# Attention stacks in DRAM with groups side by side, read in two halves, projection one step sooner

## The edit

The columns of the projection weights are ordered by digit (the 8 dimensions of a head), group and head instead of group, head and digit. In DRAM the stacks are `(query or key, 96 rows, group, token)`, so two groups of one row are 2 KB side by side; `kblk` is `(row, head in group, group, token)`. The stacks are read by halves of two groups: five DMAs for each half, in pieces of 2 KB in place of 1 KB, each half with a semaphore of its own and its own wait for the shifted products; the score matmul of step 0 waits for the first half, that of step 8 for the second. Projection goes from step 3 to 2, its rounding from 4 to 3, its remainder from 5 to 4; the second transposition of the heads goes from step 2 to 3, and what follows it one or two steps later.

```diff
...
         gate_rows = nc.dram_tensor("gate_rows", (4 * B, D), F32, kind="Internal").ap()
-        stacks = nc.dram_tensor("stacks", (2 * H * 3, DK, S), F32, kind="Internal").ap()
+        stacks = nc.dram_tensor("stacks", (2, M_ROW, HG, S), F32, kind="Internal").ap()
...
         T["norm"] = {"stats": sb("stats", [P, TB * SB, 6]), "mv": sb("mv", [P, TB * SB, 2]), "veps": sb("veps", [P, 8]),
...
             T["qs"] = [hold(f"qs{i}", [P, HG, S], F32R) for i in range(2)]
-            T["kblk"] = [hold(f"kblk{i}", [P, HG, HB, S], F32R) for i in range(2)]
+            T["kblk"] = [hold(f"kblk{i}", [P, HB, HG, S], F32R) for i in range(2)]
             T["vaug"] = [hold(f"vaug{i}", [P, TB * H * QUAD + QUAD // 2]) for i in range(2)]
...
             prepare(nc, T, A, loads, sems)
...
             return w.rearrange("p (f i a) k -> p a f i k", i=HB, a=2)[:, a]
+
+        def by_digit(w, a):
+
+            return w.rearrange("p (d f a i) -> p a d f i", i=HB, d=DK, a=2)[:, a]
+
+        def by_head(w, a):
+
+            return w.rearrange("p (f i a) d -> p a d f i", i=HB, a=2)[:, a]
...
         raw = tmp("raw", [P, 4, B])
...
                     for j, w in enumerate((wq, wk)):
-                        nc.scalar.activation(by_group(T["wqk_hi"][:, j, :].rearrange("p (h k) -> p h k", k=DK), a), by_row(w[:, :, :], a),
-                                             ACT.Copy).then_inc(s["whi"], 1)
+                        nc.scalar.activation(by_digit(T["wqk_hi"][:, j, :], a), by_head(w[:, :, :], a), ACT.Copy).then_inc(s["whi"], 1)
                 for a in range(2):
...
                 dve.wait_ge(s["rows"], 16)
-                nc.vector.tensor_copy(T["kblk"][0][M_ROW:P, :, :, :], T["rows"][M_ROW:P, :, :].unsqueeze(3).to_broadcast([P - M_ROW, HG, HB, S])
+                nc.vector.tensor_copy(T["kblk"][0][M_ROW:P, :, :, :], T["rows"][M_ROW:P, :, :].unsqueeze(3).to_broadcast([P - M_ROW, HB, HG, S])
                                       ).then_inc(s["blocks"], 1)
...
                     for j, w in enumerate((wq, wk)):
-                        hi, lo = (by_group(T[name][:, j, :].rearrange("p (h k) -> p h k", k=DK), a) for name in ("wqk_hi", "wqk_lo"))
-                        nc.vector.tensor_tensor(lo, by_row(w[:, :, :], a), hi.bitcast(F32), ALU.subtract).then_inc(s["wlo"], 1)
+                        hi, lo = (by_digit(T[name][:, j, :], a) for name in ("wqk_hi", "wqk_lo"))
+                        nc.vector.tensor_tensor(lo, by_head(w[:, :, :], a), hi.bitcast(F32), ALU.subtract).then_inc(s["wlo"], 1)
                 dve.wait_ge(s["x"], 16)
...
                 dve.wait_ge(s["mod_ps"], 1)
...
         s = sems("a", [c + "_" + n for c in "nf" for n in NORM_SEMS] +
-                 ["ht_ps", "ht", "ht_hi", "ht_lo", "v_ps", "v", "qk_ps", "qk_hi", "qk_lo", "stack_out", "stack", "max",
+                 ["ht_ps", "ht", "ht_hi", "ht_lo", "v_ps", "v", "qk_ps", "qk_hi", "qk_lo", "stack_out", "stack0", "stack1", "max",
                   "s_ps", "nm_hi", "nm", "mt_ps", "mt", "st_ps", "pt", "pv", "us", "ut_ps", "rec", "o",
...
-                    need(sp, s["stack"], STACK_IN * b)
-                    rows = stacks[:, :, :].rearrange("(k h c) d s -> k c h d s", k=2, c=3)
+                    for half in range(2):
+                        need(sp, s[f"stack{half}"], STACK_IN * b)
+                    rows = stacks[:, :, :, :].rearrange("k (i c d) g s -> k c (d g) i s", i=HB, c=3)
                     for kind, c, name in ((0, 0, "qk_hi"), (1, 0, "qk_hi"), (0, 2, "qk_hi"), (1, 1, "qk_hi"), (0, 1, "qk_lo"), (1, 2, "qk_lo")):
...
-                def read_stacks(b, par):
-
-                    sp.wait_ge(s["stack_out"], STACK_OUT * (b + 1))
-                    need(sp, s["st_ps"], 16 * (b - 1))
-                    rows = stacks[:, :, :].rearrange("(k g i c) d s -> k i (c d) g s", k=2, g=HG, i=HB)
+                def read_stacks(b, half, par):
+
+                    if half == 0:
+                        sp.wait_ge(s["stack_out"], STACK_OUT * (b + 1))
+                    need(sp, s["st_ps"], 16 * (b - 2) + HALF * (half + 1))
+                    g = slice(2 * half, 2 * half + 2)
                     for i in range(HB):
-                        sp.dma_start(kblk[par][i * STACK:(i + 1) * STACK, :, i, :].bitcast(F32), rows[1, i]).then_inc(s["stack"], 16)
-                    sp.dma_start(qs[par][0:M_ROW, :, :].bitcast(F32),
-                                 stacks[0:3 * H, :, :].rearrange("(g n) d s -> (n d) g s", g=HG)).then_inc(s["stack"], 16)
+                        r = slice(i * STACK, (i + 1) * STACK)
+                        sp.dma_start(kblk[par][r, i, g, :].bitcast(F32), stacks[1, r, g, :]).then_inc(s[f"stack{half}"], 16)
+                    sp.dma_start(qs[par][0:M_ROW, g, :].bitcast(F32), stacks[0, :, g, :]).then_inc(s[f"stack{half}"], 16)
...
                     rows = gate_rows[B * site:B * (site + 1), :].rearrange("(a b) d -> a b d", a=1)
...
                         write_stacks(b + 1)
-                        read_stacks(b + 1, 1 - par)
+                        for half in range(2):
+                            read_stacks(b + 1, half, 1 - par)
                 write_stacks(0)
-                read_stacks(0, 0)
+                for half in range(2):
+                    read_stacks(0, half, 0)
                 sp.dma_start(gate_rows, T["g_rows"][:, :]).then_inc(loads["rows"], 16)
...
                     sp.dma_start(dst[:, :], A[name]).then_inc(loads["weights"], 16)
...
                             output(b - 2, 0)
-                        if tail and k == 3:
+                        if nxt and k == 4:
+                            low(b + 1)
+                        if tail and k == 5:
                             output(b - 2, 1)
-                        if nxt and k == 5:
-                            low(b + 1)
                         if front and k == 6:
...
                         if nxt2 and k == 8:
...
                 norm_vector_apply(nc, dve, s, "n", tiles(1), N, 1)
-                nc.vector.tensor_copy(kblk[1][M_ROW:P, :, :, :], T["rows"][M_ROW:P, :, :].unsqueeze(3).to_broadcast([P - M_ROW, HG, HB, S])
+                nc.vector.tensor_copy(kblk[1][M_ROW:P, :, :, :], T["rows"][M_ROW:P, :, :].unsqueeze(3).to_broadcast([P - M_ROW, HB, HG, S])
                                       ).then_inc(s["blocks"], 1)
...
                             maxima(b - 1, 1, 1 - par)
-                        if nxt and k == 4:
+                        if nxt and k == 3:
                             high(b + 1)
...
                             products(b - 1, 0)
-                        if tail and k == 7:
+                        if tail and k == 8:
                             act.wait_ge(s["ot_ps"], b - 1)
...
                             nc.scalar.activation(ots[:, :], mb[:, 0:S], ACT.Copy).then_inc(s["ots"], 1)
...
                     g, qt, ip = STEPS[k]
+                    if k % HALF == 0:
+                        pe.wait_ge(s[f"stack{k // HALF}"], STACK_IN * (b + 1))
                     if k == 0:
-                        pe.wait_ge(s["stack"], STACK_IN * (b + 1))
                         if isinstance(b, int) and b == 1:
...
                         pe.wait_ge(s["max"], 16 * b + k - 1)
-                    nc.tensor.matmul(ring[k % 2][:, :, :].rearrange("p a n -> p (a n)"), qs[par][0:M_ROW, g, qt * P:(qt + 1) * P],
-                                     kblk[par][0:M_ROW, g, 2 * ip:2 * ip + 2, :].rearrange("p a n -> p (a n)"),
+                    nc.tensor.matmul(ring[k % 2][:, :, :], qs[par][0:M_ROW, g, qt * P:(qt + 1) * P],
+                                     kblk[par][0:M_ROW, 2 * ip:2 * ip + 2, g, :],
                                      start=True, stop=True).then_inc(s["s_ps"], 1)
...
                 def maxima(b, half, nxt2):
...
                     for a in range(2):
-                        last = nc.tensor.matmul(st[k % 2][:, a, :], kblk[par][:, g, 2 * ip + a, nt * P:(nt + 1) * P], qs[par][:, g, :],
+                        last = nc.tensor.matmul(st[k % 2][:, a, :], kblk[par][:, 2 * ip + a, g, nt * P:(nt + 1) * P], qs[par][:, g, :],
                                                 start=True, stop=True)
...
                             maxima(b - 1, 1, nxt)
-                        if tail and k == 2:
+                        if nxt and k == 2:
+                            project(b + 1)
+                        if tail and k == 3:
                             heads(b - 2, 1)
-                        if nxt and k == 3:
-                            project(b + 1)
                         if front and k == 5:
                             values(b, par)
-                        if tail and k == 6:
+                        if tail and k == 7:
                             outputs_transposed(b - 2)
...
                             maxima(b, 0, nxt2)
```

More of the change, by code:

```diff
@@ L43, in row_constants @@
 def row_constants():
-    rows = np.zeros((P, HG, HB), np.float32)
+    rows = np.zeros((P, HB, HG), np.float32)
```

(4 more changed lines are left out.)

## The program it belongs to

```python
h = _layernorm(x) * (1 + ca) + sa
Q = jnp.einsum('bsd,hdk->hbsk', h, W_query)
K = jnp.einsum('bsd,hdk->hbsk', h, W_key)
V = jnp.einsum('bsd,hdv->hbsv', h, W_val)
attn = jax.nn.softmax(norm * jnp.einsum('hbqk,hbnk->hbqn', Q, K), axis=-1)
heads = jnp.einsum('hbqn,hbnv->hbqv', attn, V)
x = x + ga * jnp.einsum('hbqv,hve->bqe', heads, W_out)
```

## Where the time went without the edit

| | |
|---|---|
| time, median of 3 | 633.62 us (630.82 to 635.31) |
| the profiled execution | 636.39 us, span 634.6 us |
| PE busy | 519.4 us (82%) |
| PE weight loads | 409.7 us (65%) |
| DVE busy | 400.2 us (63%) |
| ACT busy | 298.4 us (47%) |
| POOL busy | 150.5 us (24%) |
| DMA | 34077 packets, 22.16 MB |
| score matmuls | 128, 64.5 us |
| maxima | 128, 86.2 us |

### Its profile

The page is one execution under the profiler, slowest core; times in us unless marked ns, Lnnn a source line. Parts: engine busy times, 40 slices in busy tenths (PEclk is TensorE's granted clock), DMA queues, the critical chain, the costliest instruction groups (busy, mean ns, idle before and its releaser), DMA issues. The chain is left out here.

```text
span 634.6 us, 9376 instructions
## 1 busy us (share of the span) xinstructions
PE 519.4 (82%) x3098; PEld 409.7 (65%) x3098; DVE 400.2 (63%) x1065; ACT 298.4 (47%) x513; POOL 150.5 (24%) x171
## 2 busy tenths in 40 slices
PE   2348889899986579889999999768736899999985
PEld 2235667666654458678777788456625788888874
DVE  7437877788777466786976867346633565555541
ACT  1106666667675335547446554322302344555452
POOL 4411110100000026454554556502111111111000
PEclk9999998999999589999999999668956899999999
DMA  9363333233221000000000000000000000000002
GB/s 205 91 179 85 97 100 99 64 88 95 56 78 56 18 0 2 0 0 2 0 2 2 0 1 2 0 1 0 2 0 1 0 2 1 0 0 2 2 7 60
DMA packets 34077, 22.16 MB, mean 35 GB/s; under 512 B 12699, under 2 KB 32757, under 8 KB 34037
## 3 DMA queue, kind: packets, MB, share of 16 engines
q1 hardware_dynamic: 27266, 21.45, 12.4%
q10 hardware_dynamic: 6770, 0.21, 0.6%
HBM read 14.29 MB, written 7.36 MB: 34 GB/s over the span
## 5 line engine op out<-in xcount | busy, mean ns | idle before, releaser
L587 DVE TENSOR_REDUCE a_mx<-a_ring 128x2 f32<-128x512 f32 x128 | 86.2, 686 | 36.2 <-PE a_ring L739 36.1
L954 POOL TENSOR_TENSOR e_aw_lo<-e_aw,e_aw_hi 128x512 fp32r<-128x512 f32 x68 | 88.4, 1307 | 67.7 <-ACT e_aw_hi L1105 67.6
L642 ACT ACTIVATE a_pt<-a_st 128x512 f32<-128x512 f32 x128 | 74.8, 596 | 39.4 <-PE a_st L762 38.4
L739 PE MATMUL a_ring<-a_kblk,a_qs 96*128 96x512 f32 x128 | 64.5, 510 | 21.4 <-DMA a_qs<-stacks 18.5
L1032 DVE TENSOR_TENSOR e_su<-e_sg,e_u 128x512 f32<-128x512 f32 x68 | 46.5, 684 | 37.8 <-PE e_u L1163 23.0
L1100 ACT ACTIVATE e_sg<-e_g 128x512 f32<-128x512 f32 x68 | 40.4, 594 | 52.4 <-PE e_g L1163 52.2
L762 PE MATMUL a_st<-a_qs,a_kblk 128*128 128x256 f32 x256 | 55.8, 300 | 1.2 <-ACT a_qs L634 1.2
L1105 ACT ACTIVATE e_aw_hi<-e_aw 128x512 fp32r<-128x512 f32 x68 | 42.4, 627 | 26.0 <-DVE e_aw L1041 24.4
L762 PEld LDWEIGHTS a_st<-a_qs,a_kblk 128*128 128x128 f32 x256 | 47.7, 196 | 10.3 <-ACT a_qs L634 3.4
L739 PEld LDWEIGHTS a_ring<-a_kblk,a_qs 96*128 96x128 f32 x128 | 25.9, 204 | 40.2 <-DVE a_mx L587 16.9
L1041 DVE TENSOR_TENSOR e_aw<-e_su,e_w 128x512 f32<-128x512 f32 x64 | 43.9, 688 | 8.2 <-POOL e_aw_lo L954 1.5
(11 more groups left out here) (318 smaller groups left out, 1173.7 us busy)
## 6 DMA issues: line engine op xcount, KB each, us to landing
stacks<-a_qk_hi SPq DMA_DIRECT2D x32, 128.0 KB, 2.4
a_kblk<-stacks SPq DMA_DIRECT2D x32, 96.0 KB
a_qs<-stacks SPq DMA_DIRECT2D x8, 384.0 KB
stacks<-a_qk_lo SPq DMA_DIRECT2D x16, 128.0 KB, 2.4
out_dram<-x SPq DMA_DIRECT2D x1, 896.0 KB, 4.6
p_wmod<-in_L_wmod_dram SPq DMA_DIRECT2D x2, 384.0 KB
wln_b<-n_L_ffn_expert_gate_dram SPq DMA_DIRECT2D x1, 512.0 KB, 11.0
raw<-n_L_ffn_expert_gate_dram SPq DMA_DIRECT2D x1, 512.0 KB, 9.0
```

Of the source, the lines that this page charges most:

```text
L587: nc.vector.tensor_reduce(mx[:, qt, g, 2 * ip:2 * ip + 2], ring[k % 2][:, :, :], AX.X, ALU.max).then_inc(s["max"], 1)
L642: nc.scalar.activation(pt[:, g % 2, nt, 2 * ip:2 * ip + 2, :], st[k % 2][:, :, :], ACT.Exp, scale=ATTN_SCALE).then_inc(s["pt"], 1)
L739: nc.tensor.matmul(ring[k % 2][:, :, :].rearrange("p a n -> p (a n)"), qs[par][0:M_ROW, g, qt * P:(qt + 1) * P], kblk[par][0:M_ROW, g, 2 * ...
L954: nc.gpsimd.tensor_tensor(aw_lo[:, n % HL, :], aw[:, n % AW, :], aw_hi[:, n % HL, :].bitcast(F32), ALU.subtract).then_inc(s["aw_lo"], 1)
```

## A guess before measuring

TensorE was taken as the fullest engine, stopping at every batch boundary for stacks. Boundary waits 8.7 us plus 1.5 at the start, 10 at most, less 1.5 for other waits: 633.6 - 8.5 = 625 us, range 618 to 631.

## Measured

Faster: a run takes 1.3% less time than it did.

| | before | after |
|---|---|---|
| time, median of 20 runs each | 636.29 us (630.82 to 641.89) | 627.80 us (625.28 to 636.78) |
| ratio, 95% interval | | 0.9865 (0.9844 to 0.9886) |
| the profiled execution | 636.39 us, span 634.6 | 628.36 us, span 626.6 |
| PE busy | 519.4 us | 522.7 us |
| DVE busy | 400.2 us | 400.8 us |

A forecast was written before the change was run, and what follows sets the result against it.

The forecast's parts named there:

- The boundary waits vanish: At batch boundaries: about 3 us shorter chain exceeds the mean wait of 1.2 us, so all seven boundary waits go.
- The estimate of 1.5 to 2 us for half the bytes: Reads at a batch boundary: half the bytes, in 192 pieces of 2 KB, before the first matmul save 1.5 to 2 us.
- 8.7 us of waits give 8.7 us: At the seven batch boundaries after the start: removing their waits, about 1.2 us each, saves their full sum, 8.7 us.
- 1.5 us aside for such waits: Across attention: 1.5 us taken off the gain, since TensorE, already busy 16.5 of 18 us, will meet other waits.
- The start gives 1.5 us: Wait before the first score matmul of attention: 1.5 us of its 9.8 us saved.
- The sooner projection and the later shifted product bring the reads forward: Chain before a boundary: projection, rounding, remainder one step sooner, 1.1 us; first half not awaiting last shifted product, at most 0.4.
- The transposes that moved go to steps with the same work: Inside a window: moved transposes meet equal work, and matmul, reduction and exponential counts don't change; no gain or loss counted.
- The clock: Attention stages: clock 0.91 in one, 1.00 in others; whether the lapse follows from the wait left open, nothing counted.
- The rival on the other side: Batch boundaries: writes land 3 us later, projection delays score matmuls, each wait grows 1 us: 641 us; slower by over 1% 0.08.

## Review

### Why the prediction came out right, and which of its steps did not

The prediction was 625 us from 633.6, 8.5 us less, by removing the waits for the stacks at the batch boundaries; measured were 627.8 from 636.3, also 8.5 us less, ratio 0.9865. The main cause is that a batch window of TensorE, from step 1 to step 1 of the next, fell from about 18.2 to 16.65 us, in two parts, which by the runs are worth 0.7 and 0.6% of the time (the first after what it loses at the start): the boundary, step 15 to step 1 of the next window, fell from 3.96 to 2.96 us, which the prediction had, and the inside of the window from 14.23 to 13.69, which it put at nothing. That the sum came out to the tenth is luck. In the profiled pair the last score matmul comes 8.8 us sooner: 1.3 us from the first one's earlier start, less 2.7 lost in the first window, 6.2 gained at the six boundaries behind it and 4.0 inside the windows, of which 1.1 is one window's lower clock.

**The boundary waits vanish: right.** With only the first half of the stacks' bytes ahead of a window's first score matmul, no boundary but the first has a wait for them in any kernel that reads by halves, and the boundary takes 2.96 us in place of 3.96. Read whole again (in rows of 4 KB, behind the old condition) the waits came back at five of seven boundaries, 0.55 to 1.58 us, and the ratio was 0.9887. The time alone does not tell that kernel from the kernel after, whose interval overlaps; the waits do. With the steps moved and nothing else the ratio was 0.9937 (0.9905 to 0.997), with the halves and the new layout on top 0.9865 (0.9844 to 0.9886). That halves bring it and pieces don't is shown: with halves in 1 KB pieces the kernel took 0.9845 of before, and at the start, from the last issue to the matmul, whole reads took 3.98 us in 1 KB and 4.10 us in 4 KB rows, halves 2.32 us in 1 KB and in 2 KB. The estimate of 1.5 to 2 us for half the bytes was right, at 1.7. The Trainium skill, "DMA: Bandwidth & Descriptors", section Specifications, has 512 B as the smallest transfer for line rate. The runs agree as far as they go, since 1, 2 and 4 KB, all above it, land alike.

**8.7 us of waits give 8.7 us: wrong by a third.** Summed over all seven boundaries, step 15 to step 1 went from 26.8 to 21.2 us, 5.6 us. Of the 3.1 us that are missing, 1.4 are waits one instruction on: at five boundaries the first shifted product of a window waits 0.15 to 0.34 us for an exponential of ScalarE (kernel after, timeline):

```profile
90.46 0.48 PE L751 MATMUL a_ring<-a_kblk,a_qs 96*128 96x512 f32 x1
...
90.65 1.77 ACT L653 ACTIVATE a_pt<-a_st 128x512 f32<-128x512 f32 x3
...
91.28 0.50 PE L774 MATMUL a_st<-a_qs,a_kblk 128*128 128x256 f32 x2 [0.33 <-ACT a_pt L653]
```

The prediction had set 1.5 us aside for such waits, and that size was right. The other 1.7 us are the first boundary: it had lost a wait of 1.09 us and yet grew from 3.39 to 4.04 us, since its matmuls ran at a lower clock, as the next part shows.

**The start gives 1.5 us: right where it was looked for, and paid back.** The wait before the first score matmul fell by 2.0 us, from 9.83 to 7.85. From there to step 1 of the second window it takes 20.9 us, where every kernel with whole reads takes 18.2 to 18.6 and every one with halves 20.9 to 21.6. Wait and first window together lost 0.7 us (20.89 + 7.85 against 18.19 + 9.83). Two things stand in that stretch, a stall and a lower clock.

SyncE now issues ten reads in place of five, 2 us more, before the loads behind them; the gate rows that GpSimd waits for are issued at 44.62 in place of 42.27, and land 4.9 us later in place of 3.9. GpSimd's product `wo_b` then starts at 49.70 in place of 46.33, the layer norm of the third batch stands behind it on the same engine, and TensorE waits for that. The kernel after:

```profile
49.70 2.37 POOL L419 TENSOR_TENSOR wo_b<-wo_b,wo 128x1024 f32<-128x1024 f32 x1 [16.86 <-DMA wo_b<-gate_rows]
...
52.30 0.69 POOL L66 TENSOR_TENSOR rstd<-veps,neg_half 128x2 f32<-128x2 f32 x1
...
53.11 0.60 DVE L73 TENSOR_SCALAR h<-x,mv,rstd 128x128 f32<-128x128 f32 x2 [2.06 <-POOL rstd L66]
...
53.77 0.69 PE L719 MATMUL a_ma<-ident,h 128*128 128x128 f32 x2 [1.31 <-DVE h L73]
```

The stall is 1.31 us and so only 0.2 us more than the wait for the reads that stood in this stretch before. The rest, about 2.4 us, is that the same matmuls take longer. The sixteen products of the first boundary, in the kernel after:

```profile
57.56 1.94 PE L786 MATMUL a_u<-a_pt,a_vaug 128*32 128x256 f32 x16
```

before:

```profile
56.98 1.07 PE L774 MATMUL a_u<-a_pt,a_vaug 128*32 128x256 f32 x16
```

and the same products in the kernel with whole reads in 4 KB rows, at a place where the granted clock is 0.50:

```profile
159.17 1.94 PE L783 MATMUL a_u<-a_pt,a_vaug 128*32 128x256 f32 x16
```

So the first window runs at the lower of the two clock levels (1.2 in place of 2.4 GHz). The profile's clock column has 1.00 there, but the traces hold no clock record ahead of a rise to 1.00, which comes at 54.2 us in the kernel before and at 60.0 in the kernel after. It comes at 59.5 to 62.4 in all five kernels with halves, each of which has the stall, 1.0 to 1.9 us long, and at 54.2 to 56.1 in all three with whole reads, none of which has it. That the later rise follows from the stall is not shown; no run removed it alone.

**The sooner projection and the later shifted product bring the reads forward: the sizes were wrong, and it wasn't needed.** The prediction had 1.1 us for the projection and at most 0.4 us for the condition on the last shifted product. In the kernel before the reads were released by that product, which ends at 86.44 where the read issues at 86.52:

```profile
86.04 0.40 PE L762 MATMUL a_st<-a_qs,a_kblk 128*128 128x256 f32 x2
```

Its queue's waits (who for whom, total us, times, longest) say the same, six times the product and three times the writes, one of the three at the start:

```profile
SPq L306 <- PE a_st L762: 14.5, 6, 2.6
...
SPq L440 <- DMA stacks<-a_qk_lo: 4.0, 3, 2.0
```

Counted from step 1, the first read issued 10.4 us on before, 9.8 with the steps moved alone (the window's own gain), 9.4 with the new condition and the old steps, and 8.5 with both. So the condition was worth 1.0 us and more, and not 0.4 at most; the projection 0.9 with the new condition, and with the old one only what the window itself got shorter. None of this is seen in the time: with halves behind the old condition the kernel took 0.9854 of before, the same as after.

**"The transposes that moved go to steps with the same work": the step that failed most, and to the good side.** The prediction put the moved steps at nothing, apart from the reads. The sooner projection pays inside the window. It fills the time in which the shifted product of step 3 waits for the maxima: steps 1 to 15 take 13.7 us in place of 14.2. With the steps moved alone, and everything else as before, the ratio was 0.9937 (0.9905 to 0.997), 4 us; with everything but the steps, 0.9929 (0.9898 to 0.996). The two add to the whole 0.9865. With the rounding and the remainder put back and the projection left where it is, steps 1 to 5 kept their 4.25 us (4.7 before), so the gain is in TensorE's order; that the kernel took 0.9918 came from VectorE, where the remainder then stood ahead of the maxima that the score matmul of step 8 waits for.

**The clock.** The prediction read TensorE as busy for 15.7 to 16.5 us of each 18; its own rows have 17.1 in the middle stretch, the one with clock 0.91. The granted clock there is 0.50, the lower level, from 95.1 to 98.6 us, right behind the longest boundary wait, 1.96 us. That window is 1.1 us longer for it between steps 1 and 15, of the 8 us between the profiled pair. None of the kernels with halves has such a stretch in its windows with scores behind the first; the one with whole reads in 4 KB rows has one, at 158.5 to 161.9 us, right behind its longest boundary wait, 1.58 us. But boundary waits of 1.73 us (before) and 1.77 us (the steps moved alone) had none behind them, so the runs don't settle whether the wait brings it on. The rival on the other side, later writes and 641 us, didn't come: the writes, now 96 KB apart for neighbouring heads, land in 2.1 us after their issue, before in 2.4.

### What to carry to other kernels

A wait is worth its size only down to the next wait behind it: here 5.6 of 8.7 us came back, and 1.4 of the rest went to a wait one instruction on. Look at what the next instruction needs. When work is moved within a software pipeline, look at the engine's own order at its new and old place: a projection placed between a copy's start and its first use gained 0.5 us in each window, while the reads that it hastened gained no time; and a subtraction placed ahead of a reduction that TensorE waits for cost 0.6 us again. Splitting a transfer into halves pays where the consumer needs only the first, but every further issue takes 0.4 us of the queue from the loads behind it. At the start the 2.0 us that the halves won were lost again, in a first window 2.7 us longer, with a stall behind such a late load and with the clock's rise 5.8 us later.

### What the runs showed of the hardware

Between 1 and 4 KB the size of the pieces did not matter for these reads: at the start of attention 384 KB had landed 2.32 us after the end of the last issue in 1 KB and in 2 KB pieces, 768 KB after 3.98 us in 1 KB and 4.10 us in 4 KB rows. The second 384 KB so cost about 1.7 us, by estimate some 230 GB/s. An issue took 0.35 to 0.45 us of SyncE's queue. In the first window the score matmuls take up to 0.80 us, the sixteen products of a step 1.94, and later up to 0.51 and 1.07. The profile's clock column has 1.00 for both, but the longer ones are those that the same matmuls have at a granted clock of 0.50 further on, and the first clock record of each trace is the rise to 1.00, at 54.2 us in the kernel before and 60.0 in the kernel after: a 1.00 ahead of the first record says nothing. The granted clock fell to 0.50 right behind waits of TensorE of 1.96 and 1.58 us, and not behind others of 1.73 and 1.77. What sets either was not tried.
